# Projection and attention in one block, with another row order of the score stacks

## The diff under test

The two stages are put in one block. What attention needs of projection is waited for by semaphores: all stores to DRAM, the last values and the last use of the PSUM banks that attention takes over. Attention's SBUF tiles are allocated from the other side, the near table is made by GpSimd at the start of projection, and the rows within a third of a stack go by dimension first and by copy (q) or part (k) second.

```diff
@@ load_stack
         eng.dma_start(qs[b][rows, :, :].rearrange("p h n -> p (h n)"),
-                      q_dram[bass.ds(n, 1), r, :, :].broadcast_to((PARTS, HD, wide))).then_inc(stacked[b], 16)
+                      q_dram[bass.ds(n, 1), r, :, :].rearrange("o d w -> d o w").broadcast_to(
+                          (HD, PARTS, wide))).then_inc(stacked[b], 16)
         eng.dma_start(ks[b][rows, :, :].rearrange("p h n -> p (h n)"),
-                      k_dram[bass.ds(n, 1), :, :, :].rearrange("o r d w -> (o r d) w")).then_inc(stacked[b], 16)
+                      k_dram[bass.ds(n, 1), :, :, :].rearrange("o r d w -> d (o r) w")).then_inc(stacked[b], 16)
+KEPT = 2 * 2 * 16
+def all_kept(eng, kept):
+    for p in range(3):
+        eng.wait_ge(kept[p], KEPT * len(range(p, NCH, 3)))
@@ project
-        block = stack.enter_context(nc.Block())
+        rest_ready = places["rest_ready"]
+        kept, v_sbuf = places["kept"], places["v_sbuf"]
         @block.gpsimd
         def _(pool):
             nc.gpsimd.memset(v_ones[:, :, HD:HD + 1], 1.0).then_inc(ones_set, 1)
+            nc.gpsimd.affine_select(out=places["near_table"][:, :, :], in_=table[:, :, SEQ - P:SEQ],
+                                    compare_op=ALU.is_ge, fill=MASK_SCALE, base=0, pattern=[[0, NH], [-1, P]],
+                                    channel_multiplier=1).then_inc(places["near_made"], 1)
@@ project, SyncE
-            for p in range(3):
-                sp.wait_ge(kept[p], KEPT * len(range(p, NCH, 3)))
+            all_kept(sp, kept)
+            sp.wait_ge(v_sbuf, NCH)
@@ attend
-            return stack.enter_context(nc.sbuf_tensor("t_" + name, shape, dt))
+            return stack.enter_context(nc.sbuf_tensor("t_" + name, shape, dt, side="right"))
-        block = stack.enter_context(nc.Block())
@@ attend, TensorE, scores
                 if not first(g, 2):
                     pe.wait_ge(weighted_done, g - 1)
+                elif u == 1:
+                    pe.wait_ge(places["v_sbuf"], NCH)
@@ attend, TensorE, turn
                 pe.wait_ge(shifted, g + 1)
+                if first(g, 1):
+                    pe.wait_ge(places["rest_ready"], 2 * NCH)
@@ attend, VectorE
+            dve.wait_ge(places["rest_ready"], 2 * NCH)
             nc.vector.memset(ctxT_bank[:, :], 0.0).then_inc(bank_blank, 1)
             dve.wait_ge(near_made, 1)
@@ attend, GpSimd
-            nc.gpsimd.affine_select(out=near_table[:, :, :], in_=table[:, :, SEQ - P:SEQ], compare_op=ALU.is_ge,
-                                    fill=MASK_SCALE, base=0, pattern=[[0, NH], [-1, P]],
-                                    channel_multiplier=1).then_inc(near_made, 1)
             in_steps(nc.gpsimd, ((shift, 0),))
@@ attend, ScalarE, exp
                 if not first(g, 4):
                     act.wait_ge(averaged, g - 3)
+                elif u == 0:
+                    all_kept(act, places["kept"])
@@ program
+            block = inner.enter_context(nc.Block())
```

More of the change, by code:

```diff
@@ L804, in load_values, with project @@
     eng.dma_start(values[b][:, :], v_ones[:, bass.ds(n * wide, wide)]).then_inc(values_here[b], 16)
-def project(nc, x, y, const, y_rows, outputs_here, v_ones, q_dram, k_dram, places):
+def project(nc, block, x, y, const, table, y_rows, outputs_here, v_ones, q_dram, k_dram, places):
     with ExitStack() as stack:
@@ L831, in project @@
         xn_ready, xnT_psum, xnT_sbuf = sem("xn_ready"), sem("xnT_psum"), sem("xnT_sbuf")
[L833 to L837, removed]
-        block = stack.enter_context(nc.Block())
+        qk_psum, part0_ready, part1_ready, split_ready = (
+            sem(n) for n in ("qk_psum", "part0", "part1", "split_ready"))
+        rest_ready = places["rest_ready"]
+        kept, v_sbuf = places["kept"], places["v_sbuf"]
+        v_psum, ones_set = sem("v_psum"), sem("ones_set")
         @block.gpsimd
@@ L961, in _, with attend @@
             staged(((turn, 1), (products, 1)))
-def attend(nc, const, v_ones, table, q_dram, k_dram, places, ctx_out):
+def attend(nc, block, const, v_ones, table, q_dram, k_dram, places, ctx_out):
     GAP = 32
@@ L993, in attend @@
         gate = sb("gate", [P, W])
-        near_table = sb("near_table", [P, NH, P])
+        near_table, near_made = places["near_table"], places["near_made"]
         ctxT = [sb(f"ctxT{p}", [P, NH // PER * P]) for p in range(2)]
@@ L1002, in attend @@
             "scored", "relu_done", "weighted_done", "topped", "shifted", "turned", "exped", "averaged"))
-        bank_blank, near_made, ctxT_sbuf, turned_back, rec_done, ctx_done = (sem(n) for n in (
-            "bank_blank", "near_made", "ctxT_sbuf", "turned_back", "rec_done", "ctx_done"))
-        block = stack.enter_context(nc.Block())
+        bank_blank, ctxT_sbuf, turned_back, rec_done, ctx_done = (sem(n) for n in (
+            "bank_blank", "ctxT_sbuf", "turned_back", "rec_done", "ctx_done"))
         def in_steps(eng, stages):
@@ L1414, in program @@
                           stacked=[inner.enter_context(nc.semaphore(f"stacked{b}")) for b in range(2)],
-                          values_here=[inner.enter_context(nc.semaphore(f"values_here{b}")) for b in range(2)])
-            project(nc, x, x3, const, y_rows, outputs_here, v_ones[:, :].rearrange("p (g d) -> p g d", d=HD + 1),
+                          values_here=[inner.enter_context(nc.semaphore(f"values_here{b}")) for b in range(2)],
+                          kept=[inner.enter_context(nc.semaphore(f"kept{p}")) for p in range(3)],
+                          v_sbuf=inner.enter_context(nc.semaphore("v_sbuf")),
+                          rest_ready=inner.enter_context(nc.semaphore("rest_ready")),
+                          near_made=inner.enter_context(nc.semaphore("near_made")),
+                          near_table=inner_sb("near_table", [P, NH, P]))
+            block = inner.enter_context(nc.Block())
+            project(nc, block, x, x3, const, table, y_rows, outputs_here, v_ones[:, :].rearrange("p (g d) -> p g d", d=HD + 1),
                     q_dram, k_dram, places)
-            attend(nc, const, v_ones, table, q_dram, k_dram, places, t2)
+            attend(nc, block, const, v_ones, table, q_dram, k_dram, places, t2)
         with ExitStack() as inner:
```

## What the kernel has to compute

```python
x = x + _L0_attn_a_ref(_layernorm(x), ...)          # cosine products and a small FFN
x = x + _L0_ffn_ref(_layernorm(x), W1, W2, Wg, bg)  # 8 experts, top 1
x = x + _L0_attn_b_ref(_layernorm(x), Wq, Wk, Wv, Wo, bo, w, v)
x = x + _L0_ffn_ref(_layernorm(x), W1, W2, Wg, bg)

def _L0_attn_b_ref(x, Wq, Wk, Wv, Wo, bo, w, v):    # h = 16 heads of hd = 8
    q, k, val = (proj(Wq), proj(Wk), proj(Wv))
    R = jnp.abs(pos[:, None] - pos[None, :]).astype(x.dtype)
    R_hat = (1.0 + jnp.exp(vv)) / (1.0 + jnp.exp(vv - wv * R))
    scores = jax.nn.relu(jnp.einsum('bhqd,bhkd->bhqk', q, k)) * R_hat[None]
    scores = jnp.where(causal[None, None], -jnp.inf, scores)
    attn = jax.nn.softmax(scores / np.sqrt(hd).astype(x.dtype), axis=-1)
    ctx = jnp.einsum('bhqk,bhkd->bhqd', attn, val)
    ...
    return ctx @ Wo + bo
```

## The kernel as it stood

| | before |
|---|---|
| median of 3 runs, us | 817.53 (814.85 to 820.72) |
| the profiled execution, us | 818.04 |
| its span in the profile, us | 815.6 |
| TensorE clock granted, mean share of full | 0.832 |
| busy: TensorE / VectorE / ScalarE / GpSimd, us | 556.5 / 478.6 / 373.9 / 490.6 |

### One profiled run, no edit

One profiled execution on the slowest core, in us unless ns is written; L12 is line 12 of the kernel. 1 busy time (PEld: TensorE's weight loads), 2 busy tenths in 40 slices (PEclk: granted clock), 3 DMA queues, 4 the chain that ended last, 5 costly groups with the idle time before them and its releaser, 6 DMA issues. The chain is left out here.

```text
span 815.6 us, 17123 instructions
## 1 busy us (share of the span) xinstructions
PE 556.5 (68%) x5170; PEld 465.2 (57%) x5171; DVE 478.6 (59%) x1725; ACT 373.9 (46%) x677; POOL 490.6 (60%) x497
## 2 busy tenths in 40 slices
PE   0098989810009998375399999999999860039996
PEld 0056657610009998243288888888877760029996
DVE  0378888439804444483378888887875663014442
ACT  1466886432002222164187878787877210013321
POOL 3547777216754556264387878787875534726555
PEclk9985776755559999599599999999999775559998
DMA  9991000001222331357223342323320001223331
GB/s 236 292 303 31 0 2 1 0 0 69 86 91 73 95 92 59 104 152 213 75 78 99 90 102 92 99 87 102 86 82 1 1 1 58 103 84 96 94 92 37
DMA packets 58229, 70.51 MB, mean 86 GB/s; under 512 B 6437, under 2 KB 50730, under 8 KB 55888
## 3 DMA queue, kind: packets, MB, share of 16 engines
q1 hardware_dynamic: 48400, 55.33, 24.5%
q0 software_dynamic: 5568, 12.63, 4.4%
q10 hardware_dynamic: 4224, 2.10, 0.9%
HBM read 38.50 MB, written 30.09 MB: 84 GB/s over the span
## 5 line engine op out<-in xcount | busy, mean ns | idle before, releaser
L1186 POOL TENSOR_TENSOR t_weighted<-t_weighted,t_top 128x1024 f32<-128x1024 f32 x96 | 180.8, 1894 | 45.7 <-DVE t_top L1146 30.5
L1208 ACT ACTIVATE t_probs<-t_turned 128x512 f32<-128x512 f32 x192 | 104.1, 599 | 17.1 <-PE t_turned L1081 17.0
L721 PE MATMUL e_xT_bank<-ident,e_xt 128*128 128x128 f32 x78 | 22.8, 294 | 118.2 <-DMA e_xt<-slots 115.1
L1081 PE MATMUL t_turned<-ident,t_weighted 128*128 128x128 f32 x768 | 102.4, 277 | 0.6 <-ACT t_probs L1208 0.4
L647 ACT ACTIVATE e_hidT<-e_hid_bank 128x512 f32<-128x512 f32 x78 | 46.6, 597 | 115.4 <-PE e_hid_bank L729 115.4
L688 DVE COPY e_up_w<-w 128x512 f32 x78 | 33.3, 427 | 111.4 <-PEq L412 44.1
L1154 DVE CUSTOM_DVE_ANT_0 t_weighted<-t_score,table 128x256 f32<-128x256 f32 x256 | 92.9, 421 | 2.8 <-PE t_turned L1081 2.0
L544 POOL DMA_INDIRECT slots<-routed,slot x64 | 66.5, 1039 | 46.6 <-DVE slot L498 27.7
L1081 PEld LDWEIGHTS t_turned<-ident,t_weighted 128*128 128x128 f32 x768 | 85.9, 142 | 4.5 <-issue 1.7
L729 PE MATMUL e_hid_bank<-e_xT,e_up_w 128*128 128x128 f32 x624 | 87.7, 285 | 0.2
L1201 ACT ACTIVATE t_score<-t_score 128x1024 f32<-128x1024 f32 x64 | 64.8, 1012 | 40.5 <-PE t_score L1071 39.1
(11 more groups left out here) (197 smaller groups left out, 1144.7 us busy)
## 6 DMA issues: line engine op xcount, KB each, us to landing
slots<-blank SPq DMA_DIRECT2D x2, 5011.5 KB, 32.3
e_xt<-slots SPq DMA_DIRECT2D x78, 128.5 KB, 2.1
qs<-query_parts SPq DMA_DIRECT2D x48, 192.0 KB
ks<-key_parts SPq DMA_DIRECT2D x48, 192.0 KB
query_parts<-p_split_q SPq DMA_DIRECT2D x16, 192.0 KB, 2.7
key_parts<-p_split_k SPq DMA_DIRECT2D x16, 192.0 KB, 3.8
values<-v_ones SPq DMA_DIRECT2D x16, 144.0 KB, 2.4
x<-in_L_attn_a_x ACTq DMA_DIRECT2D x8, 256.0 KB, 8.5
```

Source lines behind the costliest of these rows:

```text
L1081: last = nc.tensor.transpose(turned_bank[half][:, j * P:(j + 1) * P], weighted[u % W][:, (half * 4 + j) * P:(half * 4 + j + 1) * P], const ...
L1186: nc.gpsimd.tensor_tensor(view, view, tops[u % W][:, 0:heads].unsqueeze(2).broadcast_to((P, heads, (tile + 1) * P)), ALU.subtract).then_in ...
L1208: nc.scalar.activation(probs[u % 4][:, half * 512:(half + 1) * 512], turned_bank[half][:, :], ACT.Exp).then_inc(exped, 1)
```

## Measured

Change in run time: -3.1%.

| | before | after |
|---|---|---|
| median, us | 816.19 (814.72 to 820.72, 4 runs) | 791.88 (790.29 to 793.04, 4 runs) |
| ratio to before | | 0.9692, 95% interval 0.9646 to 0.9737 |
| span of the profiled run, us | 815.6 | 790.9 |
| mean granted TensorE clock | 0.832 | 0.844 |

The account below looks back on a forecast made before the run. The prediction took the barrier to be the limit at the seam and TensorE in attention behind it. Its sum was 817.5 - 15 (earlier first shift) + 1 (first exp) - 2 (row order) = 801.5, predicted as 802 us, range 794 to 809.

Parts of the forecast that it names:

- The step that counts 2 us for the row order: Stack loads in projection and attention: spreading them better returns 2 us of 14.2 us of waits, uncertain in sign.
- The step by which the first shift comes 15 us earlier: At the seam: without the barrier, GpSimd's first shift follows its last split at 387.4 us instead of 402.39, 15 us earlier.
- The term of 1 us given back for the first exp: Start of attention: only the first exp still waits for the last stores, needing them at about 395 us; costs 1 us.
- The step by which TensorE bounds attention, so that an earlier start moves all of it: Behind the seam: TensorE is busy 37.96 of 40 us, so an earlier start moves the whole stage by the same amount.
- faster by over 1%: Whole kernel: a gain of more than 1%, given chance 0.85; within 1% had 0.10, slower by over 1% 0.05.

## Looking back

### Why the prediction was wrong

**The main cause.** The forecast was 802 us; measured were 791.88. The change is two changes of like size, and the forecast counted one of them in full and the other at 2 us. The one that it nearly left out, the new row order of the score stacks, spreads each load of q over 8 DMA engines instead of 3 and is worth 14 to 15 us. With the new row order alone the kernel took 802.59 us against 816.47, and with the merging alone (the two stages in one block, without the barrier between them, and the old row order) 806.69. Putting the old row order back into the changed kernel cost 14.8 us (791.88 to 806.69); having the barrier with the new rows cost 10.7 us (791.88 to 802.59). (The kernel before took 816.19 us beside the changed one and 816.47 beside the others.) The single runs with the row order alone scatter, from 800.32 to 810.64 us, but the profiled runs add up: from the start of projection to the end it is 483.7 us before, 469.7 with the new rows alone, 473.7 with the merging alone and 459.7 with both. That is 14.0 us for the rows and 10.0 us for the merging, each with or without the other. What the early near table brings within the merging was not isolated.

**The step that counts 2 us for the row order, "uncertain in sign", failed.** It is worth 14 to 15 us. That the loads might spread better was named, but its size was not worked out. The forecast had both rows before it: 8.4 us of ScalarE's time in projection waiting for stores, and 5.8 us of TensorE's time waiting for stacks. It discounted them since it didn't ask what limits such a load. The window of before inside attention shows it: a DMA share of 0.36 at 95 GB/s. A third of the engines is busy although a stack is late, so the load is limited by something narrower than the whole. The queue's row of four kernels' pages (packets, MB, share): before, after, the one with each load of the changed kernel cut into halves of 12 rows, and the one with the old row order and each load of q cut into three plain loads of 8 rows:

```profile
q1 hardware_dynamic: 48400, 55.33, 24.5%
```

```profile
q1 hardware_dynamic: 48448, 55.33, 24.3%
```

```profile
q1 hardware_dynamic: 48448, 55.33, 22.5%
```

```profile
q1 hardware_dynamic: 49408, 55.34, 31.0%
```

There are 48 pairs of a q and a k load, and the new order adds exactly 48 packets of under 512 bytes. That fits loads whose number of completion writes is the number of engines that they run on: 3 for q and 12 for k before, 8 and 8 after, one more in each pair. It fits the three plain loads of q as well: 3 x 8 + 12 = 36 instead of 15 for each of 48 pairs, 1008 packets more, as measured, and the loads cut into halves, 4 x 4 = 16 for each pair, with 48448 packets as well. The Trainium skill states this rule in "DMA: Bandwidth & Descriptors", section "Why a DMA increments its semaphore by 16 and not by 1": the largest count up to 16 that divides the slowest dimension of both sides is the number of engines, and each of them writes the semaphore once. The traces agree with it to the packet. The old q load had the three copies as its slowest source dimension, hence 3 engines.

The DMA records show the spread directly. I counted how many rows of 8,192 bytes are in flight at a time, between 440 and 560 us, and how long the last stack takes from its first issue to the end of its last row (with what is left of the stack ahead of it):

| | most often in flight | none in flight | last stack, us |
|---|---|---|---|
| before | 3, for 51% of the time | 9% | 13.7 |
| after | 8, for 46% | 41% | 9.5 |
| each load cut into halves | 4, for 80% | 6% | 15.6 |
| old order, q in three plain loads | 8, for 45% (12 for 32%) | 11% | 13.4 |

A sequence of attention takes about 13.7 us, so a stack that takes as long has no slack: before, it came late six times; after, never. What the spread does to the time was shown by cutting the loads of the changed kernel into halves of 12 rows, 4 dimensions each: same bytes, same places, and the kernel went from 791.88 to 821.10 us, with 14.0 us of TensorE's waits for stacks. (Twice as many loads are issued there, but rows were in flight for 94% of the time, so the issuing was not the limit.) The number of engines isn't all of it. With the old places and q in three plain loads of 8 rows attention ran as after, but projection did not, and the kernel took 800.87 us. What the limit in projection is there was not isolated.

**The step by which the first shift comes 15 us earlier was right.** With the barrier alone taken out, the first shift came 15.5 us earlier against the start of projection, right behind GpSimd's last split as forecast. In the changed kernel it is 19.1 us, since the new rows shorten projection by another 4 us (the first query store to the last: 36.1 us before, 31.9 after).

**The term of 1 us given back for the first exp was too small.** The forecast let the first exp need the last stores at about 395 us. With the barrier alone taken out it was ready at 392.5 us and waited 5.05 us for the last store, and 5.7 us more passed between the first shift and the first refill of the values; with both parts of the change it waited 1.85 us and 2.5 us more passed. With the first two exps writing to free memory instead, and the old rows, that wait was gone, and yet the kernel took 806.88 us (ratio to before 0.9917, against 0.9881 without that): the next stack was then 4.43 us late. Behind the barrier lay the DMA queue. A wait for data had been hidden by the wait for the barrier, and taking the barrier out brought only the part of 15 us that the queue let through, about 10.

**The step by which TensorE bounds attention, so that an earlier start moves all of it, held only after the rows were changed.** After the first refill the 13 sequences took 183.4 us before and 178.5 after. In the changed kernel the gaps between refills are even, 13.58 to 13.86 us; before they ran from 13.74 to 14.81 us.

**Not forecast:** 2.5 us in the stages behind, which the change doesn't touch. TensorE's clock differs there. Two windows of 8 us from the start of the output projection (the column behind POOL's is the granted clock), before and then after:

```profile
633.56:641.56 8.00, 6.69 (x44) 6.25 (x44) 4.07 (x20) 2.92 (x5) 4.83 (x5) 0.80 0.01 3
641.56:649.56 8.00, 6.62 (x34) 6.62 (x35) 7.40 (x33) 1.76 (x3) 6.20 (x7) 0.63 0.00 0
```

```profile
611.28:619.28 8.00, 5.32 (x44) 4.87 (x44) 5.19 (x24) 2.83 (x5) 5.86 (x6) 1.00 0.01 3
619.28:627.28 8.00, 7.23 (x62) 6.76 (x62) 7.74 (x34) 2.93 (x5) 6.13 (x6) 1.00 0.00 0
```

Before, the granted clock averaged 0.80 and 0.63 of full there, so for part of the time it was at the lower of its two levels (1.2 GHz); after, it was at the upper one (2.4 GHz) in both windows. From the start of this stage to the first scatter of tokens it is 46.96 us before and 44.61 after. The other profiled kernels: 48.5 us with the barrier taken out and the old rows (48.6 with the exps moved as well), 45.1 us with the new rows alone, with q in three plain loads, and with the exps moved in the changed kernel, and 47.4 us with the loads cut into halves. The longer ones are those where stacks came late in attention, but that this causes it is not shown: the kernel with the most waits for stacks (14.0 us) lies in the middle, and in the 12 us ahead of this stage TensorE was busy for 9.75 us before and after alike.

**The chances** leaned the right way: the side of "faster by over 1%" was held likeliest.

### What to carry to other kernels

Where a transfer is late while the DMA share is far below 1, ask how its dimensions spread it over the engines before anything else: a broadcast over 3 as the slowest dimension had held a load of 24 rows to 3 of them, and changing the order of two dimensions was worth 14 us. When a barrier is taken out, price what it hid: each wait for data behind it (here stores that gate the first exp, and the next stack) comes into view in turn, and the gain is what the slowest of them allows. Two parts of a change that meet in one queue should be priced together.

### What the runs showed of the hardware

The number of rows in flight followed the slowest dimension of a load: 3, 8 and 4 at a time for loads of q of [3 copies][8 rows], [8 rows][3 copies] and [4 rows][3 copies]. The time of one row differed with the form of the load. Rows of 8,192 bytes had a median of 0.41 us in the changed kernel, 0.32 us when each load was cut into halves, and 0.88 us when q was loaded by three loads of 8 neighbouring partitions each (records that start between 440 and 560 us). In that last kernel the DMA share was 0.56 at 89 GB/s, against 0.30 at 95 GB/s in the changed kernel (440 to 480 us). The Trainium skill says in "SBUF — State Buffer", section "Door 1: The DMA port swizzle", that four neighbouring partitions share a port, so that 8 neighbouring ones reach two. That agrees with slow rows where 8 engines write 8 neighbouring partitions, but no run here varied the partitions alone.
